# Expert rows added into the output in memory, the shared layer's second half moved ahead of the expert blocks, and four weight lanes of twelve blocks for three of sixteen

### Which function is being tuned?

```python
x = x + attention(layernorm(x))
xf = layernorm(x)
logits = xf @ gate_w.T
_, topk_idx = top_k(logits + expert_bias, 2)
topk_w = sigmoid(logits)[topk_idx]; topk_w /= topk_w.sum() + 1e-10
for e in range(16):
    h = silu(xf @ w1[e].T + b1[e]) * (xf @ w3[e].T + b3[e])       # 1024 -> 512
    y = y + gatew[:, e:e + 1] * (h @ w2[e].T + b2[e])             # 512 -> 1024
hs = silu(xf @ sw1.T + sb1) * (xf @ sw3.T + sb3)                  # 1024 -> 1024
x = x + y + hs @ sw2.T + sb2
```

### Which lines change?

Four parts, which hang together:

- `xres`, which holds x after attention, is finished with the shared second layer and the experts' output biases and stored to `out` before the blocks. Its room then holds lanes 2 and 3 and the four output buffers.
- A block's rows are multiplied by their gate values at eviction and added into `out` by an indirect DMA with an add. Each waits until the one before has landed, since two blocks may hold the same token. Gates travel to the slots through the same matmul that turns the indices, in three bfloat16 parts, so that `block_hot` is 240 columns wide for 96.
- Four lanes of twelve blocks instead of three of sixteen.
- All 8192 columns of the first-layer weights are cast ahead, where the last 1024 were gathered as float32 before. The shared second layer's weights are loaded behind the casts instead of near the end.

```diff
-AHEAD, AHEAD_DMAS = 7168, 4
+CAST_DMAS = 4
...
-LANES = 3
-LANE_BLOCKS = 16
+LANES = 4
+LANE_BLOCKS = 12
...
-NY = 3
+NY = 4
...
+    ybuf = [xres[:, (NTT - NY + i) * D:(NTT - NY + i + 1) * D] for i in range(NY)]
...
+    W13 = [fmA[:, 0:8192], warena[:, 0:8192], xres[:, 0:4096].bitcast(BF16),
+           xres[:, 4096:8192].bitcast(BF16)]
+    W2 = [fmA[:, 8192:12288], warena[:, 16384:20480], fmA[:, 12288:16384], xres[:, 8192:10240].bitcast(BF16)]
+    SW2 = warena[:, 8192:16384]
...
         def gather_hidden(s):
             b, lane = block_of(s), s % LANES
-            e.indirect_dma_start(out=W13[lane][:, 0:AHEAD], out_offset=None, in_=w13_bf,
-                                 in_offset=bass.IndirectOffsetOnAxis(ap=widx[:, b:b + 1], axis=0),
-                                 bounds_check=lim, oob_is_err=False).then_inc(landed(f"w13_{lane}"), 16)
-            e.indirect_dma_start(out=W13[lane][:, AHEAD:8192], out_offset=None, in_=W["w13b"],
+            e.indirect_dma_start(out=W13[lane], out_offset=None, in_=w13_bf,
...
+        def accumulate_y(s):
+            b = block_of(s)
+            e.wait_ge(*dve.of("yev", s))
+            if s == 0:
+                for ts in range(NTT):
+                    e.wait_ge(landed(f"out{ts}"), 16)
+            else:
+                e.wait_ge(*y_stored(s - 1))
+            e.indirect_dma_start(out=out, out_offset=bass.IndirectOffsetOnAxis(ap=gidx[:, b:b + 1], axis=0),
+                                 in_=ybuf[s % NY], in_offset=None, bounds_check=lim, oob_is_err=False,
+                                 compute_op=ALU.add).then_inc(landed(f"yst{s % NY}"), 16)
...
+        e.wait_ge(*pe.of("sh3", 0, 3, 3))
+        e.dma_start(out=pieces(SW2), in_=pieces(W["sw2"])).then_inc(landed("sw2"), 16)
         e.wait_ge(*dve.of("gidx"))
         e.wait_ge(*pool.last())
         gather_x(0)
         gather_x(1)
         e.wait_ge(*dve.of("widx"))
-        e.wait_ge(landed("ahead"), 16 * AHEAD_DMAS * NE)
-        e.wait_ge(*pe.of("sh3", 0, 3, 3))
+        gather_output(1)
+        e.wait_ge(landed("ahead"), 16 * CAST_DMAS * NE)
+        e.wait_ge(*pe.of("sh3", 1, 1, 3))
         gather_hidden(0)
...
         for s in range(NBLK):
             if s + 5 < NBLK:
                 e.wait_ge(*pe.of("btr", s + 1))
                 gather_x(s + 5)
+            if s >= 2:
+                accumulate_y(s - 2)
             if s + LANES < NBLK:
                 e.wait_ge(*pe.of("bh", s, 1))
                 gather_hidden(s + LANES)
             if 1 <= s and s - 1 + LANES < NBLK:
                 e.wait_ge(*pe.of("by", s - 1))
                 gather_output(s - 1 + LANES)
...
-        for s in range(NBLK):
-            b = block_of(s)
-            e.wait_ge(*dve.of("yev", s))
-            e.dma_start(out=y_dr[b * 128:(b + 1) * 128, :], in_=ybuf[s % NY]).then_inc(landed(f"yst{s % NY}"), 16)
...
+        for ts in range(NTT):
+            e.wait_ge(*dve.of("sye1", ts))
+            e.dma_start(out=out[ts * 128:(ts + 1) * 128, :], in_=xres[:, ts * D:(ts + 1) * D]
+                        ).then_inc(landed(f"out{ts}"), 16)
```

More of the change, by code:

```diff
@@ L55 @@
     "wv": [128, 8192], "woT": [128, 8192],
-    "w13a": [NE * 128, AHEAD], "w13b": [NE * 128, 8192 - AHEAD], "w2": [NE * 128, 4096],
+    "w13": [NE * 128, 8192], "w2": [NE * 128, 4096],
     "sw13": [2, 128, 8192], "sw2": [128, 8192],
 }
-LANES = 3
-LANE_BLOCKS = 16
+LANES = 4
+LANE_BLOCKS = 12
 NBLK = (2 * N - NE) // 128 + NE
-NSLOT = NBLK * 128
 NX = 4
-NY = 3
+NY = 4
 MISS = 8192.0
@@ L119, in program @@
     W = {k: nc.dram_tensor(k, shp, F32, kind="ExternalInput").ap() for k, shp in WEIGHT_SHAPES.items()}
-    w13_bf = nc.dram_tensor("w13_bf", [NE * 128, AHEAD], BF16, kind="Internal").ap()
+    w13_bf = nc.dram_tensor("w13_bf", [NE * 128, 8192], BF16, kind="Internal").ap()
     ln2_dr = nc.dram_tensor("ln2_dr", [N, D], BF16, kind="Internal").ap()
-    y_dr = nc.dram_tensor("y_dr", [NSLOT, D], F32, kind="Internal").ap()
     cmv = np.zeros((128, 128), np.float32)
@@ L184, in program @@
     exrow, exsame = s1a[:, 64:64 + NBLK], s1a[:, 128:128 + NBLK]
-    tabs, tabw, tabm = rtmp[:, 0:96], rtmp[:, 96:144], rtmp[:, 144:192]
+    tabs, tabw, tabm = rtmp[:, 0:240], mask2[:, 0:48], mask2[:, 48:96]
+    ghi, gmid, glo = (gstat[:, i * 16:(i + 1) * 16].bitcast(BF16) for i in range(3))
     amask = scr8[:, 1792:1920].bitcast(BF16)
@@ L197, in program @@
     k0 = NR + 66
-    slots_i = keepi[:, k0:k0 + 32]
     gidx = keepi[:, k0 + 32:k0 + 80]
@@ L203, in program @@
     onehot = keepf[0:16, k0 + 512:k0 + 512 + NBLK]
-    assert k0 + 560 <= 1280
+    gslot = keepf[:, k0 + 560:k0 + 560 + NBLK]
+    assert k0 + 608 <= 1280
     b1nat = s1a[0:16, 0:512]
@@ L207, in program @@
     slot_hot = hbuf[:, 0:4096].rearrange("p (c q) -> p c q", q=128)
-    block_hot = warena[:, 16384:16384 + 32 * 96].rearrange("p (c q) -> p c q", q=96)
+    block_hot = fmB[:, 8192:8192 + 32 * 240].rearrange("p (c q) -> p c q", q=240)
     xg = [stage[0][:, :], stage[1][:, :], s1c[:, :].bitcast(BF16), s1a[:, :].bitcast(BF16)]
-    ybuf = [hbuf[:, 0:2048].bitcast(F32), pPT[:, :].bitcast(F32), scr8[:, 1024:2048]]
+    ybuf = [xres[:, (NTT - NY + i) * D:(NTT - NY + i + 1) * D] for i in range(NY)]
     xT = [hbuf[:, 2048:3072], hbuf[:, 3072:4096]]
@@ L214, in program @@
     bsil = [hbuf[:, 5120:5376].bitcast(F32), hbuf[:, 5376:5632].bitcast(F32), scr8[:, 0:128], scr8[:, 128:256]]
-    W13 = [warena[:, 8192:16384], fmA[:, 0:8192], warena[:, 0:8192]]
-    W2 = [warena[:, 16384:20480], fmA[:, 8192:12288], fmA[:, 12288:16384]]
-    SW2 = warena[:, 0:8192]
+    W13 = [fmA[:, 0:8192], warena[:, 0:8192], xres[:, 0:4096].bitcast(BF16),
+           xres[:, 4096:8192].bitcast(BF16)]
+    W2 = [fmA[:, 8192:12288], warena[:, 16384:20480], fmA[:, 12288:16384], xres[:, 8192:10240].bitcast(BF16)]
+    SW2 = warena[:, 8192:16384]
     SHARED_AT = (8192, 0)
-    yall = fmA[:, :].bitcast(F32)
     ssil = [hbuf[:, 4096:5120].bitcast(F32), pPT[:, 0:1024].bitcast(F32)]
-    gateT = [xg[3], xg[0]]
-    b2all = xg[1]
+    gateT = hbuf[0:32, 0:2048]
+    b2all = pPT[:, 1024:2048]
     brow0 = pPT[0:1, 0:1024]
@@ L272, in ybanks, with sybanks @@
         return (psC, psD) if ts % 2 == 0 else (psF, psH)
+    def sybanks(ts):
+        return (psC, psF) if ts % 2 == 0 else (psG, psB)
     wv_nat, wo_t = warena[:, 0:8192], warena[:, 8192:16384]
@@ L399, in cast_ahead @@
         def cast_ahead(x):
-            for c0 in range(0, AHEAD, AHEAD // AHEAD_DMAS):
-                c1 = c0 + AHEAD // AHEAD_DMAS
-                e.dma_start(out=w13_bf[x * 128:(x + 1) * 128, c0:c1], in_=W["w13a"][x * 128:(x + 1) * 128, c0:c1]
+            for c0 in range(0, 8192, 8192 // CAST_DMAS):
+                c1 = c0 + 8192 // CAST_DMAS
+                e.dma_start(out=w13_bf[x * 128:(x + 1) * 128, c0:c1], in_=W["w13"][x * 128:(x + 1) * 128, c0:c1]
                             ).then_inc(landed("ahead"), 16)
@@ L443, in gather_output @@
                                  bounds_check=lim, oob_is_err=False).then_inc(landed(f"w2_{lane}"), 16)
+        def accumulate_y(s):
[9 more added lines that the diff above has]
+                                 compute_op=ALU.add).then_inc(landed(f"yst{s % NY}"), 16)
         for i in range(7):
             e.wait_ge(landed(f"ln2s{i}"), LN2_STORES[i])
+        e.dma_start(out=b2all[0:16, :], in_=W["L0_ffn_b2"]).then_inc(landed("b2"), 16)
+        e.dma_start(out=b2all[16:17, :], in_=W["L0_ffn_sb2"][None, :]).then_inc(landed("b2"), 16)
         e.memset(xg[0], 0.0).then_inc(*pool.tick("xz", 0))
         e.memset(xg[1], 0.0).then_inc(*pool.tick("xz", 1))
+        e.wait_ge(*pe.of("sh3", 0, 3, 3))
+        e.dma_start(out=pieces(SW2), in_=pieces(W["sw2"])).then_inc(landed("sw2"), 16)
         e.wait_ge(*dve.of("gidx"))
@@ L463, in gpsimd_program @@
         gather_x(3)
-        e.wait_ge(*pe.of("sh3", 1, 1, 3))
+        e.wait_ge(*pe.of("sh3", 1, 2, 3))
+        gather_output(0)
+        e.wait_ge(*pe.of("sh3", 1, 3, 3))
         gather_hidden(1)
-        e.wait_ge(*pe.of("sh3", 1, 2, 3))
-        gather_output(1)
-        e.wait_ge(*pe.of("sh3", 1, 3, 3))
+        gather_output(2)
+        for ts in range(4):
+            e.wait_ge(landed(f"out{ts}"), 16)
         gather_hidden(2)
-        gather_output(2)
+        for ts in range(4, 8):
+            e.wait_ge(landed(f"out{ts}"), 16)
+        gather_hidden(3)
+        for ts in range(8, 10):
+            e.wait_ge(landed(f"out{ts}"), 16)
+        gather_output(3)
         e.wait_ge(*pe.of("btr", 0))
@@ L482, in gpsimd_program @@
                 gather_output(s - 1 + LANES)
[L483 to L488, removed]
+        accumulate_y(NBLK - 2)
+        accumulate_y(NBLK - 1)
         for i in range(NY):
             e.wait_ge(*y_stored(NBLK - 1 - i))
[L492 to L501, removed]
     def sync_program(e):
@@ L525, in sync_program @@
         e.dma_start(out=b3nat, in_=W["L0_ffn_b3"]).then_inc(landed("b3nat"), 16)
-        for s in range(NBLK):
-            b = block_of(s)
```

(127 more changed lines are left out.)

2 lines of the change are left out of this document (removed).

### Where does the old version spend its time?

The page is one execution under the profiler, slowest core; times in us unless marked ns, Lnnn a source line. Parts: engine busy times, 40 slices in busy tenths (PEclk is TensorE's granted clock), DMA queues, the critical chain, the costliest instruction groups (busy, mean ns, idle before and its releaser), DMA issues.

```text
span 875.4 us, 16699 instructions; the slowest of 8 cores (836.8 to 875.4 us)
## 1 busy us (share of the span) xinstructions
PE 720.5 (82%) x6036; PEld 424.1 (48%) x6036; DVE 393.0 (45%) x762; ACT 247.9 (28%) x508; POOL 266.9 (30%) x304
## 2 busy tenths in 40 slices
PE   1467899999799999898887598659889879878983
PEld 1233333334445444444775476547667667653331
DVE  5865734437655476321232133213332333344877
ACT  2567413354442421112232122112222222220000
POOL 0570000000010300042454255435554555314540
PEclk9879999999999999999899899889999999999997
DMA  8999999999979999988669998992792797977997
GB/s 261 261 154 107 110 117 110 105 111 122 145 109 171 140 135 116 110 210 204 155 213 252 209 248 211 266 193 89 234 240 86 222 254 242 231 170 261 304 305 306
DMA packets 54127, 163.92 MB, mean 187 GB/s; under 512 B 19817, under 2 KB 19945, under 8 KB 49440
## 3 DMA queue, kind: packets, MB, share of 16 engines
q0 software_dynamic: 39136, 115.45, 73.4%
q1 hardware_dynamic: 10368, 33.25, 10.5%
q10 hardware_dynamic: 4544, 14.16, 4.4%
HBM read 328.50 MB, written 66.58 MB: 451 GB/s over the span
## 4 chain that ended last, share of the span: by engine, by line
PE 56%; DMA 20%; issue 9%; DVE 8%; POOL 3%; ACT 3%; another core or an unknown queue 0%; DVEq 0%; SPq 0%; ACTq 0%; POOLq 0%
PE psA L539 8%; PE psB L539 7%; DMA warena<-w,hbuf 6%; DMA fmA<-y_dr,hbuf 5%; PE psG L539 4%; DMA fmA<-w,hbuf 4%; DMA warena<-w13b,hbuf 3%; PE psC L551 3%; PE psH L539 3%; PE psD L539 3%; PE psD L552 3%; PE psE L558 3%; PE psF L689 2%; PE psF L551 2%; DMA biasf<-biases 2%
## 5 line engine op out<-in xcount | busy, mean ns | idle before, releaser
L539 PE MATMUL psB<-hbuf,warena 128*128 128x128 bf16 x992 | 64.9, 223 | 13.0 <-issue 7.9
L407 POOL DMA_DIRECT2D warena<-sw x2 | 1.1, 548 | 223.7 <-PE psE L558 223.7
L539 PEld LDWEIGHTS psB<-hbuf,warena 128*128 128x128 bf16 x992 | 59.5, 100 | 19.3 <-issue 17.0
L426 POOL DMA_INDIRECT stage<-ln_dr,hbuf x24 | 24.1, 1006 | 108.8 <-DVE hbuf L1435 58.7
L499 POOL DMA_INDIRECT fmA<-y_dr,hbuf x32 | 33.7, 1053 | 54.9 <-DVE xres L1473 22.5
L1045 ACT COPY hbuf<-psE 128x1024 bf16<-128x1024 bf16 x47 | 48.3, 1027 | 2.2 <-PE psE L558 1.8
L539 PE MATMUL psA<-hbuf,warena 128*128 128x128 bf16 x512 | 35.3, 234 | 13.7 <-DMA warena<-w13b,hbuf 12.2
L558 PE MATMUL psE<-idbf,stage 128*128 128x128 bf16 x304 | 27.1, 235 | 22.8 <-DVE stage L1124 20.9
L1458 DVE SCALAR_TENSOR_TENSOR hbuf<-psB,hbuf 128x128 bf16<-128x128 f32 x32 | 9.8, 347 | 78.2 <-PE psB L539 55.3
L432 POOL DMA_INDIRECT warena<-w_bf,hbuf x31 | 30.6, 988 | 44.6 <-PE psB L539 13.4
L539 PEld LDWEIGHTS psA<-hbuf,warena 128*128 128x128 bf16 x512 | 33.8, 106 | 18.6 <-issue 16.2
(11 more groups left out here) (386 smaller groups left out, 1763.8 us busy)
## 6 DMA issues: line engine op xcount, KB each, us to landing
w_bf<-w13a POOLq DMA_DIRECT2D x64, 448.0 KB, 77.8
y_dr<-hbuf SPq DMA_DIRECT2D x16, 512.0 KB
y_dr<-pPT SPq DMA_DIRECT2D x16, 512.0 KB
out<-xres ACTq DMA_DIRECT2D x16, 512.0 KB, 9.4
y_dr<-scr SPq DMA_DIRECT2D x15, 512.0 KB
warena<-sw POOLq DMA_DIRECT2D x3, 2048.0 KB, 16.9
xres<-x_in SPq DMA_DIRECT2D x4, 1024.0 KB, 25.3
xres<-x_in ACTq DMA_DIRECT2D x3, 1024.0 KB, 18.8
```

The lines of the kernel that those rows point to most:

```text
L426: e.indirect_dma_start(out=xg[s % NX], out_offset=None, in_=ln2_dr, in_offset=bass.IndirectOffsetOnAxis(ap=gidx[:, b:b + 1], axis=0), boun ...
L539: m = e.matmul(ps, l, r, start=first and i == 0, stop=final and i == n - 1)
```

### How long did it take before?

| | us |
|---|---|
| timed, median of 3 | 873.24 |
| the profiled execution, its own time | 877.19 |
| its span, core 1 (the slowest) | 875.4 |
| TensorE busy | 720.5 (82%) |
| VectorE busy | 393.0 (45%) |
| ScalarE busy | 247.9 (28%) |
| GpSimd busy | 266.9 (30%) |

### What happened to the run time?

New time over old: 1.0635, so slower.

The changed kernel takes 930.8 us (median of 4 runs, 925.04 to 933.16); the kernel before, measured beside it, 874.67 us. The ratio is 1.0635, with a 95% interval of 1.0578 to 1.0692: slower by 56 us. In many of the later runs some cores had a granted clock of 0.81 in the shared layers while others had 1.00, so total times are taken from executions in which neither die was slowed against the other, and the experiments are compared core by core and stage by stage.

The account below looks back on a forecast made before the run. Three limits in turn: casts filling the DMA engines until 378 us, the blocks' waits through weight gathers, then the end. End, cast stall and blocks summed as 873 - 20 + 20 - 27 = 846 us, 8 times in 10 between 805 and 890.

Parts of the forecast that it names:

- The blocks: Block stage: 335 to 345 us expected for 367, a gain of about 27 us, with adds replacing the writing of y.
- The way to the other side that the prediction named: In the blocks: adds queue behind weights, GpSimd issues gathers late; another 1 us a block means 890 us; slower 0.22.
- The gain expected in the blocks from the rest of the change: In the blocks: reloads get three blocks of time, not two; first loads fall under the shared second layer; within the 27 us.
- The longer cast: Before the blocks: casts grow by 4.2 MB, 38 us; shared second weights land near 430 us, wanted at 409, stalling some 20 us.
- The end: After the blocks: of 98 us, some 62 move ahead with the shared second layer, 15 remain; about 20 us saved.

### Why was the prediction wrong?

The forecast was 846 us and a faster kernel; it is 56 us slower. The main cause is the chain of adds: every block's add into the output waits for the landing of the one before. With the adds split over two tensors, so that each waits only for the one two blocks back, the same adds with the same DMA work (295 for 298 us) were issued in 327.2 instead of 385.9 us on core 0, and that core's span fell from 909.2 to 852.2 us. That is 57 us, more than the 43 us that this core had lost, and it is below its 866.4 us before the change.

- **The blocks, forecast 27 us shorter, came out 39 us longer (367 to 406 us). This is the step that failed.** The sum took each add for the bytes that it moves, counted fewer bytes as a gain, and put the wait of each add for the one before at nothing. An add is a link in a chain: 6.7 to 7.5 us from issue to landing in a quiet stretch, plus the next issue, against 5.8 us of TensorE for a block. The blocks took 66 us more than the forecast 340; splitting the chain in two gave 60 back (387.6 to 328.0 us from the first add to the last, mean of the cores). GpSimd holds the next gathers behind the add in its program, so TensorE meets the delay as a wait for weights; that path is read from the program and the trace, and no run tests it apart from the chain. The price of the bytes was short as well: the add costs the DMA engines 1.5 us more a block than a plain store of the same rows.
- **The way to the other side that the prediction named is what happened, mis-sized and with one condition wrong.** It supposed the adds to be late because weights lie ahead of them in the queue, and allowed 1 us a block. But adds with no reload beside them take 6.1 us and more. A block took 8.6 us (406 / 47), where it was 7.8 before and 7.2 had been forecast (340 / 47): 1.4 us a block over the forecast, not 1. Nor does it help to issue the weight gathers of a step ahead of its add: the mean time from one add to the next was then 8.53 us for 8.43, and the gathers of the step after still stood behind the add.
- **The gain expected in the blocks from the rest of the change was there, and the chain took it.** With the rows stored apart by another queue, with neither chain nor add, the time from one block's output to the next was 6.51 us, where the kernel before took 7.53. That is lanes, whole cast and moved layer together; no run parts them, and that kernel leaves out the gather of the rows at the end.
- **The longer cast, priced at 38 us more, has the right size.** On core 5 the first weight gather waited for the casts until 379.4 us before and 413.9 us after, 34.5 us later. Its place was wrong. The forecast was a stall of 20 us at the second shared layer, whose weights would land near 430 us. They landed at 426 us, but TensorE came to them only at 433, so nothing stalled there. The stall came earlier: the first half of the first layer's weights, issued at 259.5 us behind the longer backlog, landed 44 us later, and TensorE waited 15.1 us for it. The other 7 us are TensorE's own work: on core 5 it is busy for 123.7 us of that stage where it was for 116.7. Half of that is the matmul that turns the indices, with 240 columns for 96: it takes 5.1 us where it took 1.6. With fewer casts ahead, the 15.1 us vanished and a wait of 24.2 us appeared at the second layer. The size of this term, 20 us for 22, is right by luck.
- **The end, forecast 20 us shorter on balance, came out 8 us shorter (98 to 64 + 26).** The 62 us for the moved layer were right (64). The rest was put at 15 us and is 26 us, since the last adds still follow each other, each landing 6.1 to 6.5 us after its issue with nothing beside it. On core 5 after the last block:

```profile
903.71 6.48 DMA out<-xres,hbuf
910.23 0.51 issue
910.94 6.14 DMA out<-xres,hbuf
917.13 0.71 issue
917.84 1.54 POOL out L452
```

Beside them stands a third limit that the forecast didn't price: GpSimd's own issue time. Its four DMAs of a step take 5.85 us in all, of which the add is 1.9 us with its gap. That is no loss while the chain is slower, but it is the next bound behind it. With the last 1024 weight columns gathered as float32 again, by a fifth DMA in each step, quiet steps took 7.15 us of issuing alone. In that run the blocks started 12.7 us earlier on core 0 and lasted 16.3 us longer; the cause of those 16.3 us stays open, as the quiet steps of the changed kernel are no shorter.

What else stays open: how much of the lower granted clock in the blocks (0.88 on core 0, and 0.95 with two chains) is a cause and how much only follows TensorE's gaps. No run separates the two. Nor does any run show a kernel that computes the same result with the moved layer and four lanes and is faster than the kernel before.

### What carries over to other kernels?

When stores become accumulations that must not overlap, price them as a chain: issue to landing plus the next issue, times their number, against the time of the work that they should hide under. Bytes come second. Either give the chain several independent targets, and price their sum at the end, or keep the plain stores and pay for a gather at the end. An in-order queue that waits for a landing holds back everything behind it, so look at which engine's program the wait stands in and how much issue time that engine has left in a step.

### What did the runs show of the hardware?

- An indirect DMA with an add took GpSimd 1.6 us to issue, and 1.0 us without the add. It cost the 16 DMA engines 1.5 us more for a block of up to 128 rows of 4 KB, at the same bytes.
- A weight gather in which every row is out of bounds, and which moves nothing, still takes GpSimd 1.0 us and a gap of 0.3 us: all 47 gathers of first-layer weights in the changed kernel took 1.00 to 1.03 us on core 5, whether they loaded weights or not.
- The second shared layer ran at one of two granted clocks, core by core and run by run. In the profile of the kernel with the adds split over two tensors its 16 output stores were issued from 438.0 to 499.9 us on core 0 (61.9 us, clock 1.00, the level of 2.4 GHz) and from 450.6 to 525.2 us on core 5 (74.6 us, clock 0.81, between the two levels). TensorE was busy without a pause on both from 450 to 500 us. In the profile of the kernel that leaves out the addition, cores 2 to 5 had 0.81 from 460 to 495 us and cores 0, 1, 6 and 7 had 1.00, with TensorE as busy on all eight. The Trainium skill, "TensorE: Matmul & The Clock Gate", Part 1, describes a peak-current limiter that takes a whole die to 13/16 of the clock, or 81.2%, once three of its cores run dense matmuls. The level of 0.81 agrees with it; the condition doesn't, since here two cores of a die had 0.81 beside two with 1.00, and in the changed kernel's own profile all eight cores were as busy from 440 to 495 us and had 1.00. The measurement decides. Since no core of the changed kernel had 0.81 there, it has no part in the time that this kernel lost.
